# A fused attention and graph layer: next batch's projections inside the turn, packed values, full-height bias operand, scaling on GpSimd

## The diff under test

- The stages become four: N (XT, QK and the scores of heads 0 and 1) for batch t+1 runs in the turn of A for batch t. `xt`, `qk_part`, `pt` and `ho` get buffers of their own; `qk_part` has one slot in place of two, `m` two in place of three.
- The values' high and low parts stand side by side in `v_both`, so one stationary tile of 128 columns holds both for a pair of heads; the two halves of the output are added afterwards (steps OV on ScalarE and VectorE, H on ScalarE and GpSimd).
- The bias matmul takes a 128-row operand: a selecting column read as 128 equal ones, and a tile that is zero but for the bias rows.
- The scaling N moves from VectorE to GpSimd; the division stays on VectorE.
- S, T and PV go by heads, in new orders; the u products go by chunks of the width. The adjacency is loaded a second time for the masks (`adj_again`).

```diff
-        v_hi = sb("v_hi", [P, NT, HC, VW], F32R)
-        v_lo = sb("v_lo", [P, NT, HC, VW], F32R)
+        bias_row = sb("bias_row", [P, H], F32R)
+        bias_of = sb("bias_of", [P, len(BIAS)], F32R)
+        v_both = sb("v_both", [P, NT, PAIRS, VW], F32R)
...
+        STAGE = {"N": 0, "A": 1, "B": 2, "C": 3}
...
+        AHEAD = {("S", 0), ("S", 1)}
...
             "pe": [
-                ("XT",), ("QK", 0), ("QK", 1), ("ht", 0), ("QK", 2), ("m", 0, 0), ("S", 0), ("m", 0, 1),
...
+                ("V",), ("AT",), ("S", 2), ("S", 3), ("ht", 0), ("T", 0), ("T", 1), ("S", 4), ("S", 5), ("PV", 0),
+                ("PV", 1), ("m", 0, 0), ("m", 0, 1), ("T", 2), ("S", 6), ("T", 3), ("lin", 0), ("m", 0, 2), ("XT",),
+                ("u", 0, 0), ("S", 7), ("QK", 0), ("u", 0, 1), ("u", 0, 2), ("T", 4), ("S", 8), ("S", 9), ("T", 5),
+                ("PV", 2), ("PV", 3), ("S", 10), ("ctx", 0), ("QK", 1), ("PV", 4), ("PV", 5), ("T", 6), ("T", 7),
+                ("ht", 1), ("PV", 6), ("PV", 7), ("T", 8), ("S", 11), ("m", 1, 0), ("lin", 1), ("m", 1, 1),
+                ("m", 1, 2), ("u", 1, 0), ("u", 1, 1), ("T", 9), ("u", 1, 2), ("QK", 2), ("PV", 8), ("T", 10),
+                ("PV", 9), ("T", 11), ("S", 0), ("S", 1), ("PV", 10), ("PV", 11), ("ctx", 1), ("O",),
...
+        def v_pair(kt, g, i):
+
+            return v_both[:, kt, g, HEAD_AT * i:HEAD_AT * i + P]
...
             def bias(o, n, start):
-                return pe.matmul(o, stack[SR:SR + 2, 1, 0, 0:P],
-                                 stack[SR:SR + 2, 0, 2 * n:2 * n + 2, :].rearrange("p a b -> p (a b)")[:, 0:H],
-                                 start=start, stop=False)
+                return pe.matmul(o, bias_of[:, n:n + 1].to_broadcast([P, P]), bias_row[:, :], start=start, stop=False)
...
                     if name == "PV":
...
+                        o = ov_bank[:, g % 2 * N:(g % 2 + 1) * N]
+                        pe.wait_ge(pt_hi_s, at(t, HEADS, h + 1))
+                        for kt in range(NT):
+                            pe.matmul(o, v_pair(kt, g, i), pt_hi[:, 2 * i + kt, :], start=i == 0 and kt == 0, stop=False)
+                        pe.wait_ge(pt_lo_s, at(t, HEADS, h + 1))
+                        for kt in range(NT):
+                            mm = pe.matmul(o, v_pair(kt, g, i), pt_lo[:, 2 * i + kt, :], start=False,
+                                           stop=i == 1 and kt == NT - 1)
...
+                    if name == "N":
+                        g, = arg
+                        wait_apart(pool, s_rn, at(t, PAIRS, g + 1))
+                        for i in range(2):
+                            for n in range(NT):
+                                p = prob[:, g % 2, i, n, :]
+                                ins = pool.tensor_scalar(p, p, rsum[:, 2 * g + i, n:n + 1], None, ALU.mult)
+                            ins.then_inc(s_norm, 1)
```

More of the change, by code:

```diff
@@ L39, in adj_resnorm_kernel @@
     BV, BO, BL = 0, 1, 2
-    VAL = [0, 128, 224, 352]
-    SLOT = [VAL[j] - HD * j for j in range(PER)]
-    VW = VAL[-1] + HD
+    VW = 7 * HD
+    HEAD_AT = 3 * HD
     SLICES = len(MATS) * HC
@@ L122, in adj_resnorm_kernel @@
         bias_raw = [bias_at(cz[:, :, :], um[:, :, :], n) for n in range(len(BIAS))]
-        bias_hi, bias_lo = ([m[0:1, :, :].rearrange("p a b -> p (a b)")[:, n * H:(n + 1) * H]
-                             for n in range(len(BIAS))] for m in (m_hi, m_lo))
+        bias_hi = [bias_at(h_hi[:, :, :], h_lo[:, :, :], n) for n in range(len(BIAS))]
+        bias_lo = [bias_at(m_hi[:, :, :], m_lo[:, :, :], n) for n in range(len(BIAS))]
         wstage = prob[:, :, :, :, :].rearrange("p a b c d -> p (a b c d)")
@@ L292, in adj_resnorm_kernel @@
-        LATE_AFTER = {"pool": {}, "sp": {"QK": 2, "V": 6}}
-        for eng in ("pe", "act", "dve"):
-            LATE_AFTER[eng] = {"QK": 2, "S": 1, "T": 2}
-        def b_bank(l, u):
[L297 to L309, removed]
@@ new lines, in stage @@
+        def stage(step):
+            return STAGE["N" if step in AHEAD else STAGE_OF[step[0]]]
+        A_BANK = {"XT0": 3, "XT1": 2, "QK0": 0, "QK1": 3, "QK2": 1, "V0": 1, "V1": 3, "O0": 2, "O1": 3, "AT": 2,
+                  **{f"S{h}": h % 2 for h in range(HEADS)}, **{f"P{h}": 2 + h % 2 for h in range(HEADS)},
+                  **{f"H{c}": 4 for c in range(HC)}}
+        FREED = {"XT0": (xtl_s, 2, 1), "XT1": (xtl_s, 2, 2), "AT": (at_done, 1, 1)}
+        for k in range(HC):
+            FREED[f"QK{k}"], FREED[f"H{k}"] = (qk_lo, HC, k + 1), (ot_sum, HC, k + 1)
@@ new lines, in adj_resnorm_kernel @@
+        for k in range(NT):
+            FREED[f"V{k}"], FREED[f"O{k}"] = (v_lo_s, NT, k + 1), (o_sum, NT, k + 1)
+        for k in range(HEADS):
+            FREED[f"S{k}"], FREED[f"P{k}"] = (s_neg, 2 * HEADS, 2 * k + 2), (pt_lo_s, HEADS, k + 1)
+        for l in range(LAYERS):
+            for k in range(2):
+                FREED[f"T{l}{k}"], FREED[f"L{l}{k}"] = (h_lo_s, 4, 2 * l + k + 1), (l_lo_s, 4, 2 * l + k + 1)
+                FREED[f"U{l}{k}"], FREED[f"C{l}{k}"] = (u_mask, 4, 2 * l + k + 1), (z_ready, 4, 2 * l + k + 1)
+            for k in range(HC):
+                FREED[f"M{l}{k}"] = (m_lo_s, 6, 3 * l + k + 1)
@@ new lines, in units @@
+        def units(name, *arg):
+            pair = lambda u: [u + "0", u + "1"]
+            of = {"XT": lambda: pair("XT"), "QK": lambda m: [f"QK{m}"], "V": lambda: pair("V"), "AT": lambda: ["AT"],
+                  "S": lambda h: [f"S{h}"], "T": lambda h: [f"P{h}"],
+                  "PV": lambda h: [f"H{h // PER}"] if h % PER == 0 else [], "O": lambda: pair("O"),
+                  "ht": lambda l: pair(f"T{l}"), "lin": lambda l: pair(f"L{l}"), "ctx": lambda l: pair(f"C{l}"),
+                  "m": lambda l, c: [f"M{l}{c}"], "u": lambda l, c: pair(f"U{l}") if c == 0 else []}
+            return of[name](*arg)
@@ new lines, in adj_resnorm_kernel, with bank_of, bank_free @@
+        USERS = [(u, stage(step)) for step in ORDERS["pe"] for u in units(*step)]
+        B_BANK = [u for u, _ in USERS if u not in A_BANK]
+        def bank_of(u):
+            return A_BANK[u] if u in A_BANK else 5 + B_BANK.index(u) % 3
+        def b_bank(l, u):
+            return bank[bank_of(f"{u[0]}{l}{u[1]}")]
+        def bank_free(pe, u, body, fixed):
+            users = [(v, g) for v, g in USERS if bank_of(v) == bank_of(u)]
+            i, back = [v for v, _ in users].index(u), 0
+            for _ in range(2 * len(users)):
+                i -= 1
+                if i < 0:
+                    i, back = len(users) - 1, back + 1
+                v, g = users[i]
+                if fixed and not 0 <= body - back - g < B:
+                    continue
+                freed, per, k = FREED[v]
+                pe.wait_ge(freed, at(body - back - g, per, k))
+                return
@@ L322, in steps @@
             late = EARLY
             for name, *arg in ORDERS[eng]:
[L324 to L327, removed]
+                t = body - stage((name, *arg))
+                if not fixed or 0 <= t < B:
+                    yield name, arg, t, fixed and t == 0, not fixed or t + 1 < B
+                    for _ in range(LATE_AFTER[eng].get(name, 0) if fixed and body == 1 else 0):
@@ L341, in turns @@
-            body(None, None, B - 1, False, False, False)
+            for k in range(3):
+                body(k, True)
+            with eng.Fori(3, B - 1) as k:
+                body(k, False)
+            for k in range(B - 1, B + 3):
+                body(k, True)
         def wait_apart(eng, s, value):
@@ L381, in _, with body @@
             sp.wait_ge(s_blo, len(BIAS))
+            sp.wait_ge(s_bsel, 2 + len(BIAS))
             for n in range(len(BIAS)):
-                for part, row in ((bias_hi, SR), (bias_lo, SR + 1)):
-                    sp.dma_start(r32(stack[row:row + 1, 0, 2 * n:2 * n + 2, :].rearrange("p a b -> p (a b)")[:, 0:H]),
-                                 r32(part[n])).then_inc(s_brow, 16)
+                for part, row in ((bias_hi, HD * n), (bias_lo, HD * n + 1)):
+                    sp.dma_start(r32(bias_row[row:row + 1, :]), r32(part[n])).then_inc(s_brow, 16)
             for i in range(EARLY, EARLY + LSTAGE):
                 load_slice(i)
-            def body(ta, tb, tc, first_a, first_b, more):
-                for name, arg in steps("sp", ta, tb, tc):
+            def body(k, fixed):
+                for name, arg, t, first, more in steps("sp", k, fixed):
                     if name == "XT" and more:
-                        sp.wait_ge(xt_full, at(ta, 2, 2))
-                        load_x(ta + 1)
+                        sp.wait_ge(xt_full, at(t, 2, 2))
+                        load_x(t + 1)
                     if name == "W" and arg[0] + LSTAGE < SLICES:
@@ L398, in body @@
                         c, = arg
-                        sp.wait_ge(qk_lo, at(ta, HC, c + 1))
-                        part = qk_part[:, c % 2, :, :]
+                        if not first:
```

(185 more changed lines are left out.)

490 lines of the change are left out of this document (203 added, 287 removed), and 28 rows, old and new, of the table ORDERS.

## The program it belongs to

```
q, k, v = x @ Wq.T, x @ Wk.T, x @ Wv.T + bv          # split into 12 heads
scores  = q @ k.T * 384**-0.5 + 2 * adj              # per head, 256 x 256
p       = softmax(scores), rows that are all zero give 0
x1      = layernorm(x + (p @ v) @ Wo.T + bo)
h = x1
for l in 0, 1:
    u   = (h @ (h @ Wl.T).T on and above the diagonal, h @ (h @ Wr.T).T below it) * 384**-0.5
    e   = exp(u) * adj
    ctx = e / (rowsum(e) + 1e-10) @ (h @ Wlin.T + b_lin)
    h   = relu(layernorm'(ctx) * ln_a + ln_b)
out = layernorm(x1 + h)
```

## Baseline

| | |
|---|---|
| median of 3 runs | 2389.32 us |
| profiled execution, its span | 2390.98 us, 2389.3 us |
| busy in the span: PE, DVE, ACT, POOL | 2227.3, 1698.1, 1473.6, 397.7 us |
| busy in 1200 to 1272 us: PE, DVE, ACT, POOL | 68.90, 53.46, 46.43, 12.54 us; granted clock 1.00 |
| busy in 0 to 100 us: PE | 63.49 us; granted clock 0.81 |
| busy in 2320 to 2390 us: PE | 40.46 us; granted clock 0.82 |
| scaling of the probabilities, L914 on DVE | x768, 350 ns each, 220.1 us |
| product of the same size on POOL, L1082 | x128, 738 ns each |
| value products with the low part, L558 on PE | x768, 295 ns each |

### Its profile

One profiled execution on the slowest core, in us unless ns is written; L12 is line 12 of the kernel. 1 busy time (PEld: TensorE's weight loads), 2 busy tenths in 40 slices (PEclk: granted clock), 3 DMA queues, 4 the chain that ended last, 5 costly groups with the idle time before them and its releaser, 6 DMA issues.

```text
span 2389.3 us, 51109 instructions
## 1 busy us (share of the span) xinstructions
PE 2227.3 (93%) x15030; PEld 2064.0 (86%) x15030; DVE 1698.1 (71%) x5479; ACT 1473.6 (62%) x4831; POOL 397.7 (17%) x620
## 2 busy tenths in 40 slices
PE   5899999999999999999999999999999999999985
PEld 5788888988888988888988888988888988888985
DVE  4577777777777777777777777777777777777673
ACT  4566755666755666755666755666755666755562
POOL 0010121110121110121110121110121110121111
PEclk8899999999999999999999999999999999999998
DMA  5112222112222111222111222111222112222110
GB/s 164 45 38 48 64 64 57 43 43 49 64 64 57 43 44 47 64 64 57 42 45 47 64 64 57 44 42 48 64 64 57 43 43 48 64 64 57 34 31 14
DMA packets 132681, 128.43 MB, mean 54 GB/s; under 512 B 22052, under 2 KB 132648, under 8 KB 132648
## 3 DMA queue, kind: packets, MB, share of 16 engines
q1 hardware_dynamic: 132648, 128.03, 21.6%
HBM read 39.86 MB, written 12.58 MB: 22 GB/s over the span
## 4 chain that ended last, share of the span: by engine, by line
PE 84%; DVE 8%; issue 3%; ACT 2%; SPq 1%; DMA 1%; POOL 0%; DVEq 0%; POOLq 0%; ACTq 0%
PE bank L428 10%; PE bank L443 9%; PE bank L438 8%; PE bank L439 8%; PE bank L430 8%; PE bank L429 8%; PE bank L540 6%; PE bank L561 5%; PE bank L557 4%; PE bank L558 4%; PE bank L447 4%; PE bank L525 4%; PE bank L600 2%; DVE stat_b L998 1%; PE bank L651 1%
## 5 line engine op out<-in xcount | busy, mean ns | idle before, releaser
L724 ACT ACTIVATE prob<-prob,nmax 128x256 f32<-128x256 f32 x768 | 382.5, 504 | 0.0
L735 ACT ACTIVATE qk_part<-bank 128x512 fp32r<-128x512 f32 x384 | 207.9, 593 | 225.2 <-PE bank L540 137.2
L719 ACT ACTIVATE junk<-prob 128x256 bf16<-128x256 f32 x768 | 312.1, 414 | 1.3 <-DVE nmax L897 1.3
L1082 POOL TENSOR_TENSOR ex<-ex,adjT 128x256 f32<-128x256 f32 x128 | 91.6, 738 | 1323.0 <-ACT ex L797 1323.0
L897 DVE CUSTOM_DVE_ANT_0 prob<-bank,adj_in 128x256 f32<-128x256 f32 x768 | 279.1, 420 | 44.3 <-PE bank L525 31.7
L920 DVE TENSOR_TENSOR qk_part<-bank,qk_part 128x512 fp32r<-128x512 f32 x384 | 245.4, 680 | 84.5 <-ACT qk_part L735 84.2
L438 PE MATMUL bank<-h_hi,w_hi 128*128 128x256 f32 x1152 | 290.4, 281 | 1.8 <-ACT h_hi L775 1.4
L439 PE MATMUL bank<-h_hi,w_lo 128*128 128x256 f32 x1152 | 289.9, 281 | 0.0
L540 PE MATMUL bank<-ident,prob 128*128 128x128 f32 x1536 | 214.8, 283 | 70.2 <-DVE qk_part L920 69.9
L698 ACT ACTIVATE qk_part<-bank 128x512 fp32r<-128x512 f32 x96 | 57.4, 598 | 332.4 <-DMA stack<-qk_part 228.0
L540 PEld LDWEIGHTS bank<-ident,prob 128*128 128x128 f32 x1536 | 180.2, 145 | 87.4 <-issue 84.0
(11 more groups left out here) (136 smaller groups left out, 5889.5 us busy)
## 6 DMA issues: line engine op xcount, KB each, us to landing
stack<-qk_part SPq DMA_DIRECT2D x1152, 64.0 KB, 2.0
xin<-in_x_dram SPq DMA_DIRECT2D x32, 384.0 KB, 3.9
x<-in_x_dram SPq DMA_DIRECT2D x32, 384.0 KB, 3.1
out_dram<-cz SPq DMA_DIRECT2D x32, 384.0 KB, 2.4
adj_in<-in_adj_dram SPq DMA_DIRECT2D x32, 256.0 KB, 2.7
prob<-in_L_gnn_Wq_dram SPq DMA_DIRECT2D x3, 192.0 KB, 2.6
prob<-in_L_gnn_Wk_dram SPq DMA_DIRECT2D x3, 192.0 KB, 3.9
prob<-in_L_gnn_Wv_dram SPq DMA_DIRECT2D x3, 192.0 KB, 4.5
```

What stands on the lines that cost most here:

```text
L719: act.activation(junk[:, n, :], prob[:, g % 2, h % 2, n, :], ACT.Abs, accum_out=asum[:, h, n:n + 1]).then_inc(s_abs, 1)
L724: act.activation(p, p, ACT.Exp, bias=nmax[:, h, n:n + 1], scale=-1.0, accum_out=esum[:, h, n:n + 1]).then_inc(s_exp, 1)
```

## On the chip

The edit cost 4.9% of the run time.

The changed kernel takes 2506.10 us (median of 4 runs, 2503.29 to 2510.97), the kernel before 2390.37 us beside it: 1.0486 of its time, interval 1.0465 to 1.0507. It is slower by 116 us where 200 us less were forecast. The profiled execution took 2510.97 us, its span is 2509.3 us, the mean granted clock 0.960 (0.975 before).

What follows compares the result with a forecast made beforehand. TensorE, busy 68.90 of 72.00 us, was taken to bound the turn. Value products, bias disturbance, old wait and a charge for new waits and filling gave 2389 - 91 - 85 - 40 + 15 = 2188 us, range 2125 to 2265.

Steps and rivals of the forecast that it cites:

- Fewer value products: TensorE's value products: four matmuls a head in place of six, 24 fewer a batch, 91 us less in all.
- The bias disturbance: Two-row bias matmuls delay neighbouring TensorE issues, 100 us in all; a 128-row operand was to bring back about 85 us.
- The wait of 69.9 us: First probabilities' transposes wait behind scores' preparation at the turn's start; work done a turn ahead was to remove some 40 us.
- GpSimd's scaling off TensorE's path: Scaling, about 0.7 us each, brings GpSimd to some 30 us a turn; VectorE loses 7 us, latency grows 1.5 us a pair.
- 15 us for new waits and filling: Charge added to the forecast time for new waits and the longer filling: 15 us.
- The way to the other side: Transposes wait 1.5 us more a pair behind GpSimd's scaling, 290 us against 176 saved: about 2500 us; chance of slower 0.08.

## Review

### Why the prediction was wrong

**Main cause.** With the changed lists TensorE waits 9.6 us a turn where it waited 3.0: 205 us more in 31 turns, and more than the matmuls it saves. 7.1 of the 9.6 us are the transposes waiting for the scaled probabilities (224.0 us in all). The whole sum, against the kernel before: 90 us less of matmul issue, 22 us less in the rest of the turns (what is neither issue nor wait: bias disturbance, pipeline refill, slower clock), 205 us more of waits and 26 us more of filling and draining, together 120 us more between the spans. The forecast had 91 us less of issue, 85 us less of bias disturbance and, for waits and filling together, 25 us less (an old wait shortened by 40, 15 charged for new ones).

What makes these waits is shown for one place: the division of heads 6 and 7 stood 8 us behind its input in VectorE's list, and moving that division and its scaling alone took the kernel from 2506.1 to 2413.2 us, 93 of the 116 us by which the change is slower. That is still 225 us above the forecast. The transposes then wait 151.8 us for the scaling at other places, and whether these come from places in the lists or from GpSimd's pace was not tried. With the scaling back on VectorE in the same lists the kernel took 2546.2 us, with as many waits (9.6 us a turn), now for VectorE's own results. But VectorE's scaling was slower there wherever a GpSimd operation on two tiles ran beside it, 469 ns in the mean against 350, so this run does not clear GpSimd's slower scaling of its part.

**Fewer value products, 91 us: right as issue time.** Counted over a batch, the undisturbed issue fell from 62.8 to 59.9 us, 2.8 us as said.

**The bias disturbance, 85 us: right as a mechanism.** With the 128-row operand three issues around a bias take 0.53 us, where the two-row one took 0.92.

**What the two are worth together, 176 us: too much.** With only these savings, put into the old lists, the kernel took 2284.3 us against 2390.6: 106 us. A gain in issue was taken for a gain in time, as TensorE was busy 68.90 of 72 us; but with 6 us less to do its waits rose from 3.0 to 4.5 us a turn even in the old lists. In the new lists with the scaling on VectorE they were worth still less: two more matmuls a head cost 44 us, not 91, and the two-row bias made the kernel 29 us faster.

**The wait of 69.9 us, 40 us of it forecast to go: gone, but misread.** It was taken for the first transposes waiting at the turn's start for the preparation of scores, which the work done a turn ahead would end. The trace has it in the middle of the turn: the second pair's transposes wait 1.9 us for VectorE to split the first pair's. It went in lists that place these steps otherwise, so the work done ahead is not shown to be the reason. It was already a wait made by the place of a step in a list, and new ones of three times its size came.

**GpSimd's scaling off TensorE's path, 15 us for new waits and filling: the step that failed.** That GpSimd would be busy for some 30 us of a turn was read as room, but every transpose waits for its result: 224.0 us of TensorE's time. The 15 us were to cover all new waits and the filling; waits grew by 205 us though the old one went, and filling by 26. Two sizes were off as well. One scaling was put at 0.7 us from a product of 738 ns; it takes 950, so a pair is about 2.4 us later (four times 950 less 350 ns), not 1.5. Filling and draining (163.7 to 190.2 us) grew by more than the whole charge. The Trainium skill (GPSIMD Engine Reference, 4.1 Engine selection) calls one-input work on GpSimd roughly line-rate and two-input work about twice as slow as VectorE. This trace differs on the first: the scaling, with one tile and a value per row as its inputs, takes 950 ns there against 350 on VectorE in the kernel before. On the second it comes near: 735 ns for a product of two tiles on GpSimd, 418 for a difference of that size on VectorE (L1049).

**The way to the other side, 2500 us: the right mechanism, its number by luck.** Being slower was given 8 chances in 100; the way there priced transposes that wait behind GpSimd's scaling at 290 us, with 176 us saved on matmuls and the old wait left. The waits behind the scaling are 224 us, the turns gave back 112 us on matmuls, the old wait went, and others came, as 48.2 us behind ScalarE's split of a graph layer's operand (m_hi); the errors nearly cancel. The scaling on GpSimd alone, in the old lists, cost 252 us (2641.7 us).

**The clock, not in the sum.** The mean granted clock fell from 0.975 to 0.960, and to 0.93 with the scaling on VectorE. It was 1.00 in the 10 us ahead of the two waits of 1.2 us, 0.79 in the 8 us around them. The Trainium skill (TensorE: Matmul & The Clock Gate, What's actually happening) says that the lower clock is the default and activity releases it; the trace agrees, in that the clock fell with the two waits and was back at 1.00 in the busy stretch behind them. So a wait costs more than its length: moving the one division took away 2.1 us of waits (9.6 to 7.5 us a turn) and 3.1 us of turn, and with it the granted clock of the turns rose from 0.98 to 1.00.

**Open.** Not tried: whether the other waits for GpSimd's scaling (151.8 us) go with other places in the lists, and how fast lists made for this change with VectorE's scaling would be. That the two-row bias ran 29 us faster than the 128-row one with the scaling on VectorE is explained in part: it shifted the steps so that the first pair's scaling no longer ran beside a GpSimd product (1.14 us in place of 2.69), the wait behind the values' low part fell by 68 us, and the granted clock rose from 0.93 to 0.961. How much of the 29 us is due to each is not known.

### What to carry to other kernels

A matmul saved is worth its issue distance only while nothing else ends the wait behind it; after such a saving, follow the chain that feeds TensorE step by step through each engine's list, and put a step where its input is ready, not where it was before. Moving work to an idle engine lengthens the chain by the difference of the two durations, and that difference, not the idle share, is what has to fit. One step on the wrong side of unrelated work can cost nearly what the change brings (93 us here, where the two matmul savings alone brought 106), and the trace names them: an input long done and a late start with no releaser.

### What was not expected of the hardware

- GpSimd takes longer to scale 128x256 by a value per row (950 ns mean, 917 the shortest) than to multiply two such tiles (735 ns); VectorE scales in 350 ns.
- With a GpSimd operation on two tiles running beside it, a scaling of 128x256 on VectorE took 0.8 to 1.15 us in place of 0.35 (153 of 768 with the scaling back on VectorE in the new lists; 2 of 768, 0.74 and 0.79 us, in the kernel before). So work on GpSimd can lengthen VectorE's though neither waits for the other's result.
- Waits of only 1.2 us, two in 8 us, came with a fall of the granted clock from 1.00 to 0.79 in that stretch.
- A stationary operand read as one column repeated 128 times costs nothing extra: its matmul starts 0.18 us behind the one ahead, and the next 0.17 to 0.18 us later, as ordinary ones do.
